# First pair of a decoder layer: sums of x on VectorE, other order of weight splits and value sigmoids

### What does this kernel compute?

```python
# x: (2, 512, 1024), ctx_4096: (2, 1024, 1024)
qkv = silu(x @ qkv_w.T)                     # 32 heads of 128: q, k, v
scores = (q @ k.T) * decay                  # causal, by head
attn = scores @ v                           # linear attention with block decay
normed = norm_w * attn * rsqrt(mean(attn * attn) + 1e-5)
x = layernorm(x + (sigmoid(x @ gate_w.T) * normed) @ out_w.T)
x = layernorm(x + matmul(fake_quant(x), fake_quant(ctx_4096)))
x = layernorm(x + ffn(x))                   # gelu, 16 heads, permuted columns
```

### What was edited?

Of the first pair only: x_t2 and x_t4 are done by VectorE and not by GpSimd. The last quarter of x is loaded ahead of the gate weights. The second half of the value weights is split before the x blocks and before the value parts. The gate's weight blocks are split in the order 0, 2, 1 of their parts, the last after x block 4. The last value part of the second batch moves from ahead of product 1 into the gate's place after product 6. The value silus (end_v) move from the gate's place after product 7 to query (first halves) and key (second halves), each after product 2. In key, the split of the next weights' part 0 moves from after product 2 to after product 7, and the constants of the quantisation move from the gate to after key's product 4.

```diff
--- before.py
+++ after.py
@@ -186,7 +186,7 @@
         lo = self.tick("w_lo")
         for block in ((0, 1), (2, 3), (4, 5, 6))[part]:
             item["ready"][block] = lo
-        if part == 2:
+        if len(item["ready"]) == 7:
             self.pair_slot_free[item["slot"]] = self.tmp_free = lo
             self.w_ready[wp] = item["ready"]
             self.pairs_split += 1
@@ -598,8 +598,8 @@
     load_next()
     x_load(1)
     x_load(3)
+    x_load(2)
     load_next()
-    x_load(2)
     plan.load_decay(0)
     plan.load_decay(1)
     plan.add("dummy")
@@ -608,28 +608,27 @@
     plan.x_split(0)
     plan.split_vo(0)
     x_sum("x_t1")
-    plan.x_split(2)
-    for v in vs:
-        plan.part_v(v, 0)
     plan.split_vo(1)
     load_next()
+    plan.x_split(2)
     plan.x_split(1)
-    for v in vs:
-        plan.part_v(v, 1)
     plan.x_split(3)
+    for part in range(2):
+        for v in vs:
+            plan.part_v(v, part)
+    plan.split_pair(0)
+    x_sum("x_t3")
+    plan.split_pair(2)
     for v in vs:
         plan.part_v(v, 2)
-    plan.split_pair(0)
-    x_sum("x_t3")
     plan.x_split(5)
     x_sum("x_t2")
     plan.add("x_t4", split=plan.x_block[1])
     plan.tick("x_t4")
-    plan.split_pair(1)
-    split_pair(2)
-    for v in vs:
-        plan.part_v(v, 3)
+    plan.part_v(vs[0], 3)
     plan.x_split(4)
+    split_pair(1)
+    load_next()
     plan.x_split(6)
 
     def product_pair(kind, n, slots):
@@ -687,11 +686,14 @@
         def gate(r):
             return lambda: plan.gate_out(r)
 
+        def end_v(b, half):
+            return lambda: plan.end_v(vs[b], half)
+
         product_pair("gate", n, {
-            "p7": [lambda v=v, half=half: plan.end_v(v, half) for half in range(2) for v in vs] + [part(0)],
-            "p6": [gate(0)],
+            "p7": [part(0)],
+            "p6": [lambda: plan.part_v(vs[1], 3), gate(0)],
             "p5": [part(1)],
-            "p4": [part(2), lambda: plan.add("quant_consts")],
+            "p4": [part(2)],
             "p3": [gate(1)],
         } if first else {
             "start": [score(0)],
@@ -704,7 +706,13 @@
             "p3": [gate(1), split_vo] + ([plan.stash_scale] if stash else []),
         })
         gate_rest = [gate(3), gate(2)]
-        product_pair("q", n, {"p1": gate_rest, "p7": [part(0)], "p6": [part(1)], "p4": [part(2)]} if first else {
+        product_pair("q", n, {
+            "p1": gate_rest,
+            "p7": [part(0)],
+            "p2": [end_v(0, 0), end_v(1, 0)],
+            "p6": [part(1)],
+            "p4": [part(2)],
+        } if first else {
             "p1": [attend(3)] + gate_rest + [value(0)],
             "p7": [part(0)],
             "p6": [part(1)],
@@ -721,7 +729,13 @@
         if not first:
             plan.load_decay(n * GH)
             plan.load_decay(n * GH + 1)
-        product_pair("k", n, {"p2": [part(0)], "p5": [part(1)], "p3": [part(2)]} if first else {
+        product_pair("k", n, {
+            "p7": [part(0)],
+            "p2": [end_v(0, 1), end_v(1, 1)],
+            "p5": [part(1)],
+            "p4": [lambda: plan.add("quant_consts")],
+            "p3": [part(2)],
+        } if first else {
             "p1": [split_vo],
             "p6": out(0, 1),
         } if last else {
@@ -1306,6 +1320,16 @@
             dve.wait_ge(sem["xm_in2"], 16)
             dve.wait_ge(sem["x_t1"], 1)
             dve.tensor_tensor(t3, c.x2p[1][:, QT:KT, :], t3, ALU.subtract).then_inc(sem["x_t3"])
+        elif kind == "x_t2":
+            dve.wait_ge(sem["x_t1"], 1)
+            dve.wait_ge(sem["xm_in2"], 16)
+            dve.tensor_tensor(c.t2_32.rearrange("p (k s) -> p k s", k=QT), c.t1_32.rearrange("p (k s) -> p k s", k=QT),
+                              c.x2p[1][:, QT:KT, :], ALU.add).then_inc(sem["x_t2"])
+        elif kind == "x_t4":
+            t4 = c.x2p[0][:, QT:KT, :]
+            dve.wait_ge(sem["x_t2"], 1)
+            dve.wait_ge(sem["x_lo"], st["split"][1])
+            dve.tensor_tensor(t4, c.t2_32.rearrange("p (k s) -> p k s", k=QT), t4, ALU.subtract).then_inc(sem["x_t4"])
         elif kind == "x_split":
             src, sign, _, _ = c.x_source(st["block"])
             src = src.rearrange("p k s -> p (k s)") if len(src.shape) == 3 else src
@@ -1487,16 +1511,6 @@
             pool.tensor_tensor(s2, a11, a21, ALU.add).then_inc(sem["pair_sum"])
             pool.wait_ge(sem["pair_sum"], st["s2"][1])
             pool.tensor_tensor(s4, a12, s2, ALU.add).then_inc(sem["pair_sum"])
-        elif kind == "x_t2":
-            pool.wait_ge(sem["x_t1"], 1)
-            pool.wait_ge(sem["xm_in2"], 16)
-            pool.tensor_tensor(c.t2_32.rearrange("p (k s) -> p k s", k=QT), c.t1_32.rearrange("p (k s) -> p k s", k=QT),
-                               c.x2p[1][:, QT:KT, :], ALU.add).then_inc(sem["x_t2"])
-        elif kind == "x_t4":
-            t4 = c.x2p[0][:, QT:KT, :]
-            pool.wait_ge(sem["x_t2"], 1)
-            pool.wait_ge(sem["x_lo"], st["split"][1])
-            pool.tensor_tensor(t4, c.t2_32.rearrange("p (k s) -> p k s", k=QT), t4, ALU.subtract).then_inc(sem["x_t4"])
         elif kind == "attend":
             pool.wait_ge(sem["sq"], st["sq"][1])
             pool.wait_ge(sem[st["ssq_before"][0]], st["ssq_before"][1])
```

### What does the profiler show before the change?

One profiled execution on the slowest core, in us unless ns is written; L12 is line 12 of the kernel. 1 busy time (PEld: TensorE's weight loads), 2 busy tenths in 40 slices (PEclk: granted clock), 3 DMA queues, 4 the chain that ended last, 5 costly groups with the idle time before them and its releaser, 6 DMA issues.

```text
span 2036.3 us, 28062 instructions
## 1 busy us (share of the span) xinstructions
PE 1912.5 (94%) x10842; PEld 1039.7 (51%) x10849; DVE 1256.3 (62%) x1769; ACT 849.1 (42%) x1255; POOL 443.3 (22%) x356
## 2 busy tenths in 40 slices
PE   6789999999999999999999999999999999986895
PEld 4344646464555646464645555464646465543421
DVE  7566575757575766757565657566565656568533
ACT  4443444435352434444343525343444435314552
POOL 4222121212012121212110201212121111012354
PEclk9999999999999999999999999999999999998898
DMA  4112131222112120212211111202121121401311
GB/s 167 44 37 96 42 104 42 73 68 78 52 63 83 42 89 36 104 42 73 73 42 52 63 52 42 73 22 73 42 73 42 42 73 42 174 33 52 104 57 67
DMA packets 44386, 134.01 MB, mean 66 GB/s; under 512 B 3424, under 2 KB 11744, under 8 KB 41440
## 3 DMA queue, kind: packets, MB, share of 16 engines
q1 hardware_dynamic: 32800, 119.55, 17.1%
q0 software_dynamic: 2560, 8.39, 1.3%
q10 hardware_dynamic: 8896, 4.28, 0.7%
HBM read 119.63 MB, written 12.58 MB: 65 GB/s over the span
## 4 chain that ended last, share of the span: by engine, by line
PE 85%; DVE 6%; ACT 4%; issue 3%; POOL 1%; DMA 0%; ACTq 0%; DVEq 0%; POOLq 0%
PE bank L999 19%; PE bank L1022 13%; PE bank L1023 13%; PE bank L1024 13%; PE bank L1039 5%; PE bank L1041 5%; PE bank L1040 5%; PE bank L1066 2%; PE bank L1064 1%; PE bank L1065 1%; PE bank L1133 1%; PE bank L1141 1%; DVE bank L1375 1%; DVE bank L1390 1%; ACT gate_units L1195 1%
## 5 line engine op out<-in xcount | busy, mean ns | idle before, releaser
L1022 PE MATMUL bank<-x_blocks,w_pair 128*128 128x512 f16 x1344 | 512.1, 381 | 29.2 <-DVE bank L1319 11.3
L1023 PE MATMUL bank<-x_blocks,w_pair 128*128 128x512 f16 x1344 | 512.2, 381 | 0.0
L1024 PE MATMUL bank<-x_blocks,w_pair 128*128 128x512 f16 x1344 | 511.7, 381 | 0.0
L999 PE MATMUL bank<-w_vo,gated_split 128*128 128x512 f16 x1440 | 323.4, 379 | 19.0 <-issue 13.8
L1039 PE MATMUL bank<-w_vo,x_blocks 128*128 128x256 f16 x1024 | 280.4, 274 | 11.3 <-DVE w_vo L1286 8.8
L1040 PE MATMUL bank<-w_vo,x_blocks 128*128 128x256 f16 x1024 | 280.4, 274 | 0.0
L1041 PE MATMUL bank<-w_vo,x_blocks 128*128 128x256 f16 x1024 | 280.4, 274 | 0.0
L1484 POOL TENSOR_TENSOR sums_pair<-raw_pair 128x512 f32<-128x512 f32 x48 | 68.7, 1432 | 902.1 <-DVE w_pair L1286 557.5
L999 PEld LDWEIGHTS bank<-w_vo,gated_split 128*128 128x128 f16 x1440 | 139.6, 98 | 187.8 <-issue 15.8
L1022 PEld LDWEIGHTS bank<-x_blocks,w_pair 128*128 128x128 f16 x1344 | 132.1, 98 | 187.4 <-ACT gate_units L1195 15.4
L1024 PEld LDWEIGHTS bank<-x_blocks,w_pair 128*128 128x128 f16 x1344 | 132.0, 98 | 160.3 <-issue 2.9
(11 more groups left out here) (167 smaller groups left out, 2523.0 us busy)
## 6 DMA issues: line engine op xcount, KB each, us to landing
raw_pair<-w_qk SPq DMA_DIRECT2D x32, 1024.0 KB, 5.1
raw_pair<-w_v SPq DMA_DIRECT2D x16, 1024.0 KB, 4.9
raw_pair<-w_gate SPq DMA_DIRECT2D x16, 1024.0 KB, 4.9
raw_pair<-w_out SPq DMA_DIRECT2D x16, 1024.0 KB, 4.9
decay_sb<-decay SPq DMA_DIRECT2D x32, 256.0 KB, 5.3
raw_pair<-ctx_in SPq DMA_DIRECT2D x8, 1024.0 KB, 4.9
acc<-x_t SPq DMA_DIRECT2D x4, 1024.0 KB, 11.1
ctx<-raw_pair SPq DMA_DIRECT2D x8, 512.0 KB, 2.7
```

The costliest lines, as they stand in the source:

```text
L999: last = pe.matmul(out, a, b, start=m == 1, stop=m == n)
L1022: pe.matmul(bank[:, :], w_hi, x_hi, start=fresh and k == 0, stop=False, skip_group_check=not fresh)
L1023: pe.matmul(bank[:, :], w_hi, x_lo, start=False, stop=False, skip_group_check=not fresh)
L1024: mm = pe.matmul(bank[:, :], w_lo, x_hi, start=False, stop=k == QT - 1, skip_group_check=not fresh)
```

### How fast was the old version?

| | before |
|---|---|
| median of 3 runs | 2036.39 us (2036.36 to 2037.01) |
| profiled execution, its own time | 2038.2 us |
| its span | 2036.3 us |
| granted TensorE clock, mean | 0.984 |
| TensorE (PE) busy | 1912.5 us (94%) |
| VectorE (DVE) busy | 1256.3 us (62%) |
| ScalarE (ACT) busy | 849.1 us (42%) |
| GpSimd (POOL) busy | 443.3 us (22%) |

### What was expected?

TensorE was taken to bound the kernel (94% busy), but to wait for x splits and silu chains in the first 122 us. 15.6 - 3.9 - 1.8 - 2.7 - 1.5 = 5.7 us saved, 2030.7, taken as 2031.0 us; range 2027.0 to 2034.2.

### Did it help?

Run time stayed within half a per cent, down by 0.15%.

The changed kernel takes 2034.13 us (median of 20 runs, 2033.31 to 2036.02), the kernel before 2037.12 us in the same comparison: ratio 0.9985, interval 0.9978 to 0.9992. That is 3.0 us saved, less than 0.2%. In the profiled executions the spans are 2036.3 and 2033.1 us, and the first scores start at 122.26 and 119.17 us: all of the difference has come by then. From 300 to 1500 us TensorE is busy for the same time in both traces within 0.02 us.

What follows compares the result with a forecast made beforehand.

Steps and rivals of the forecast that it cites:

- a gain in the gate: Gate: product 5 starts near 51.4 us instead of 65.09, 13.7 us, plus 1.9 us from the higher clock: 15.6 us gained.
- a loss in query: Query: two value silus ahead of u3 cost 3.9 us, and the lower clock after the gap about 1.8 us.
- a loss in key: Key: two value silus ahead of u3 cost 3.9 us, minus 1.2 us for the weight split moved ahead: 2.7 us.
- a small one by the constants: Key: the constants stand before the last key silu, whose end releases the scores; about 1.5 us lost with GpSimd idle.
- a microsecond before the first scores is one at the end: Before the first scores at 122.26 us: each microsecond won there should be one at the end, as later work follows TensorE's order.
- Its chances: Whole kernel: faster 0.64, within 0.2% 0.32, slower 0.04.
- time from the seed copy to product 5: Gate: seed copy at about 41 us, product 5 near 51.4 us, 10.4 us between them.

### Why was the prediction nearly right, and where its size was off?

**The cause.** The change saves 3.0 us (2034.13 for 2037.12 us, ratio 0.9985), all before TensorE starts the first scores at 119.17 us. Gate, query and key of a pair are seven products each, in the order 1, 7, 2, 6, 5, 4, 3. The change makes the gate phase of the first pair end 13.8 us earlier (61.03 instead of 74.84 us), and gives 10.7 us back in query and key. Of these, 9.5 us net are lost because VectorE and ScalarE now do two value silus (the silus on the value parts) ahead of u3 in each of the two; u3 is the VectorE addition that TensorE's product 5 waits for, and TensorE runs at the lower clock after the wait. The other 1.2 us are those of the constants of the quantisation, which now stand in front of the last key silu. With the silus kept in query and key but placed behind u3, the kernel took 2025.56 us (0.9944 of before), so that 8.6 us hang on the place of the silus alone; with the four silus put back in the gate, ahead of its own u3, and with them the last value part of the second batch ahead of product 1, 2027.12 us (0.9947). With the two sums of x put back on GpSimd alone it took 2036.92 us (0.9996), and the kernel before with only these sums moved to VectorE took 2033.27 us (0.9979).

**What held.** The prediction said 5.7 us by its sum and 2031.0 us, in a range of 2027.0 to 2034.2 us; 2034.13 us lies 0.07 us inside it. That it lies inside is luck: the 20 runs of the changed kernel go from 2033.31 to 2036.02 us, and the forecast sum is almost twice the 3.1 us by which the first scores moved. Its steps were a gain in the gate, a loss in query, a loss in key and a small one by the constants, and each has the sign that was forecast. That a microsecond before the first scores is one at the end held within 1 us in every kernel: first scores 3.1, 10.9, 12.7, 0.9 and 3.5 us earlier (the changed kernel, the silus back in the gate, the silus behind u3, the sums of x back on GpSimd, the sums alone on VectorE), times 3.0, 10.2, 11.8, 0.4 and 4.1 us shorter. Its chances put most on a gain over 0.2%, and that was the wrong side of the line: the measured gain is 0.15%.

**What was mis-sized.** Of the 2.6 us between 5.7 and 3.1:
- The gate, the largest miss, was put at 15.6 us (13.7 us by an earlier start of its product 5 at 51.4 us, and 1.9 us as this product runs at the full clock) and gave 13.8: 12.0 by the start at 53.06 us and 1.8 by the clock. The seed copy, the copy on ScalarE that products 2 and 6 wait for, came at 41.68 and not 41 us, and in the idle time before it (4.16 us by the trace) the clock fell: 14 matmuls of products 2 and 6 ran 0.43 us apart and not 0.22. The prediction's time from the seed copy to product 5, 10.4 us, has room for about nine such matmuls (an estimate from the spacings of the trace).
- Query was put at 5.7 us and cost 6.1: u3 came 3.9 us later against the query silu, as forecast, and the lower clock, through 11 of the 12 matmuls of product 5, cost 2.2 us and not 1.8.
- Key was put at 2.7 us and cost 3.4. Product 5 came 2.5 us later against product 7, close to the forecast 3.9 minus 1.2 us. The rest is the clock, for which the prediction put nothing here: from its start to c22, the VectorE addition that follows it, product 5 took 5.3 us with all of its 12 matmuls at the lower clock, and 4.5 us before, when 9 matmuls from its fourth on were slow. How much this is differs between traces: with the sums of x back on GpSimd, and the same wait ahead of key's product 5 (4.82 us), only 7 were slow, and key cost 2.2 us.
- The constants were put at 1.5 us and cost 1.2 us (115.86 to 117.06 us), with GpSimd idle. Beside GpSimd's sums they had taken 4.2 us in the gate, where nobody waited for them.

**The step that should have been drawn out.** The prediction counted the silus as given back and did not ask what else they could run beside. In the changed kernel VectorE was busy for 0.35 us from 60 to 70 us and TensorE for 5.29 us from 70 to 80 us. Behind u3 the same silus of query run beside product 5; they still delay c22, but TensorE waits only 0.64 us for it, and c22 comes at 78.87 us, where silus ahead of u3 gave 82.93 us.

**The sums on VectorE.** GpSimd and VectorE took turns: with the sums back on GpSimd, a 128x2048 low half that takes 2.29 us alone took 6.58 us, and it ended 2.2 us after GpSimd's sum did. The Trainium skill, "SBUF — State Buffer", section "Who interferes with whom", says that a VectorE instruction with two SBUF inputs contends with a GpSimd one that reads SBUF, and that the ports they share are an exclusive lock. The traces agree, by the ends just given. The move is worth 2.8 us in the changed kernel (2036.92 for 2034.13 us) and 4.1 us alone (2033.27 us, ratio 0.9979, interval 0.9970 to 0.9988).

**Left open.** Against the kernel before, the one with the silus back in the gate is 10.2 us faster, and the sums alone give 4.1 of these. No run separates the rest, but the traces say where it arises. The gate ends at 65.76 us, and at 71.34 us with the sums alone: 5.6 us, from the earlier split of the second half of the value weights, the order of the x blocks, value parts and gate's weight blocks, and the load order together. Key is 3.1 us shorter than in the kernel before (19.6 for 22.7 us from query's c22 to key's): with the split of the next weights ahead of product 2, its u3 keeps TensorE waiting for 0.89 and not 2.28 us, and no matmul of product 5 runs at the lower clock. The prediction had put 1.2 us for that move; beside the silus ahead of u3 it was worth about 1.4 us (3.9 less the 2.5 us by which product 5 came later). The constants take 1.2 us back. By the first scores these parts make 7.4 us, by the median times 6.1.

### What carries over to other kernels?

Where engines run in the order of one list, work that nobody waits for goes behind the short instruction that releases the bottleneck engine, not ahead of it: here moving two silus in query and two in key behind a 0.69 us addition was worth 8.6 us, almost three times the whole change. Count for each wait of TensorE what it adds at the lower clock afterwards, as a range and not as one number, and count it also where a wait exists already and only grows. Before a large elementwise operation is given to GpSimd, see whether VectorE has work with two float32 inputs from SBUF in the same stretch: the two take turns, and each is charged with the other's time.

### What did the runs show of the hardware?

- The stretch at the lower clock after a wait of TensorE of 4 to 5 us was not of fixed length. In the changed kernel it was 14 matmuls of 512 columns after the 4.16 us wait at 38 us, 11 after the 4.71 us wait at 73 us, and 14 after the 4.81 us wait at 99 us: 3.0, 2.2 and 2.9 us lost. With the sums of x back on GpSimd, 12 followed the 4.71 us wait of query and 7 the 4.82 us wait of key: 2.4 and 1.4 us. The prediction's 1.8 and 1.9 us are about nine each time.
- A shorter wait can be followed by slow matmuls too: in the kernel before, after 2.28 us without work at 106.6 us, three matmuls of key's product 5 ran 0.22 us apart and then nine slower ones, mostly 0.43 us apart.
- GpSimd's 128x2048 float32 addition takes 4.53 us when it gets the first turn, and 5.89 to 6.57 us when it has to wait for one of VectorE's first. In the kernel before the two additions of this kind count as 13.0 us of busy time, so the waiting looks like work of the engine that waits.
- Three of the constants' additions, on one column each, took 1.06 to 1.24 us beside GpSimd's 1.27 us sums, each ending with one of them, and 0.15 us with GpSimd idle: even a tiny VectorE instruction can wait for a whole one of GpSimd.
